# A maximum pass over 32 contraction rows, four in a row in the work list

### What is the reference?

```python
q = (dst @ Wq.T).reshape(B, T_q, H, D_K)
k = (src @ Wk.T).reshape(B, T_k, H, D_K)
v = (src @ Wv.T).reshape(B, T_k, H, D_K)
scores = jnp.einsum('bqhd,bkhd->bhqk', q, k)
scores = scores + bias[None]
scores = jnp.where(mask, scores, -1000000000.0)
attn = jax.nn.softmax(scores, axis=-1)
out = jnp.einsum('bhqk,bkhd->bqhd', attn, v).reshape(B, T_q, H * D_K)
```

### What does the change do?

Two things change. The maximum pass no longer contracts all 128 partitions (64 with high parts, 64 with low parts of the keys), but only the 32 partitions that hold the high parts of the pair's two heads; so it waits for the high parts alone, and four passes of one half lie in four different row groups. And in the list of uses, four passes are put into one slot as a group, after both key products of the chunk or after its second value product.

```diff
-            yield (j, c, "K", 0), 1.3
-            yield (j, c, "V", 0), 1.0
-            yield from (((j, c, "A", p), 0.8) for p in range(2))
-            yield (j, c, "K", 1), 1.3
-            yield from (((j, c, "A", p), 0.8) for p in range(2, 4))
+            yield [(j, c, "K", 0)], 1.3
+            yield [(j, c, "V", 0)], 1.0
+            yield [(j, c, "K", 1)], 1.3
+            yield [(j, c, "A", p) for p in range(4)], 3.2
             if len(CHUNKS[c]) > 2:
-                yield (j, c, "V", 1), 1.0
-            yield from (((j, c, "A", p), 0.8) for p in range(4, PAIRS))
-        yield from (((j, 0, "S", i), 0.6) for i in range(2))
+                yield [(j, c, "V", 1)], 1.0
+            yield [(j, c, "A", p) for p in range(4, PAIRS)], 3.2
+        yield from (([(j, 0, "S", i)], 0.6) for i in range(2))
...
-        for use, share in listed:
-            slots[NKT * (j - 1) - LEAD + int(NKT * done / whole)].append(use)
+        for group, share in listed:
+            slots[NKT * (j - 1) - LEAD + int(NKT * done / whole)].extend(group)
             done += share
...
             if i % 4 == 0:
-                pe.wait_ge(k_lo, 4 * x + 2 * (i // 4) + 2)
+                pe.wait_ge(k_hi, 4 * x + 2 * (i // 4) + 2)
                 pe.wait_ge(qh_ready, j + 1)
-            mm = pe.matmul(bank(n)[:, 0:w], qh[:, j % QR, i // 2, (i % 2) * P:(i % 2) * P + P], kHL[par][:, i // 2, k0:k0 + w],
-                           start=True, stop=True)
+            r0 = 64 * (i // 2 % 2) + 32 * (i % 2)
+            rows = slice(r0, r0 + 32)
+            mm = pe.matmul(bank(n)[:, 0:w], qh[rows, j % QR, i // 2, (i % 2) * P:(i % 2) * P + P],
+                           kHL[par][rows, i // 2, k0:k0 + w], start=True, stop=True)
```

### What does the profiler show before the change?

The page is one execution under the profiler, slowest core; times in us unless marked ns, Lnnn a source line. Parts: engine busy times, 40 slices in busy tenths (PEclk is TensorE's granted clock), DMA queues, the critical chain, the costliest instruction groups (busy, mean ns, idle before and its releaser), DMA issues. The chain is left out here.

```text
span 1488.6 us, 35201 instructions
## 1 busy us (share of the span) xinstructions
PE 1350.4 (91%) x14106; PEld 1111.3 (75%) x14106; DVE 963.5 (65%) x2488; ACT 817.7 (55%) x1493; POOL 648.4 (44%) x514
## 2 busy tenths in 40 slices
PE   4589999999999999999999977567979999999997
PEld 2478888888888888888888854235857777777775
DVE  4466665766676657666766522665876676676677
ACT  1047776667767766677677652345634444444443
POOL 1344333424333434243334001744137777777664
PEclk9789999999999999999999988798989999999999
DMA  2322332223223322332232124000010111101000
GB/s 72 108 61 71 89 79 60 71 76 93 60 71 78 90 60 71 76 86 67 71 77 76 36 67 176 1 1 1 1 57 9 49 57 57 57 1 58 1 0 29
DMA packets 69761, 86.48 MB, mean 58 GB/s; under 512 B 18800, under 2 KB 57312, under 8 KB 68192
## 3 DMA queue, kind: packets, MB, share of 16 engines
q1 hardware_dynamic: 69600, 84.25, 20.2%
HBM read 54.85 MB, written 3.15 MB: 39 GB/s over the span
## 5 line engine op out<-in xcount | busy, mean ns | idle before, releaser
L502 ACT ACTIVATE pT<-ps,mcols 128x512 f32<-128x512 f32 (+1 forms) x416 | 311.6, 775 | 111.5 <-PE ps L439 73.2
L558 POOL TENSOR_TENSOR cL<-ctx,cH 128x512 fp32r<-128x512 f32 (+1 forms) x64 | 122.1, 1908 | 512.5 <-ACT cH L463 429.9
L521 DVE CUSTOM_DVE_ANT_0 ps<-ps,mneg 128x512 f32<-128x512 f32 (+1 forms) x384 | 235.1, 644 | 55.4 <-PE ps L406 51.4
L514 DVE TENSOR_TENSOR kHL<-ps,kHL 64x512 fp32r<-64x512 f32 (+2 forms) x256 | 146.6, 573 | 167.1 <-ACT kHL L476 162.7
L438 PE MATMUL ps<-qh,kHL 128*128 128x256 f32 (+1 forms) x832 | 219.1, 286 | 0.0
L439 PE MATMUL ps<-q,k 128*128 128x256 f32 (+1 forms) x832 | 214.6, 281 | 0.0
L1408 ACT ACTIVATE f_part<-f_psU,f_gate 128x256 f32<-128x256 f32 x256 | 107.3, 471 | 162.3 <-PE f_psU L1526 162.3
L406 PE MATMUL ps<-kHL,qh 128*128 128x512 f32 (+2 forms) x512 | 181.3, 384 | 10.9 <-POOL qh L581 5.0
L1367 POOL TENSOR_TENSOR f_acc<-f_acc,f_part 128x512 f32<-128x512 f32 x128 | 165.3, 1291 | 31.4 <-ACT f_part L1408 31.2
L476 ACT ACTIVATE kHL<-ps 64x512 fp32r<-64x512 f32 (+2 forms) x256 | 127.3, 497 | 70.8 <-PE ps L393 66.3
L1425 DVE SCALAR_TENSOR_TENSOR f_vh<-f_psV,f_gate,f_vh 128x128 f32<-128x128 f32 x448 | 155.0, 346 | 7.4 <-PE f_psV L1498 0.5
(11 more groups left out here) (207 smaller groups left out, 2928.6 us busy)
## 6 DMA issues: line engine op xcount, KB each, us to landing
k<-kHL SPq DMA_DIRECT2D x192, 128.0 KB, 2.4
ctx<-in_ctxT SPq DMA_DIRECT2D x32, 512.0 KB, 4.2
vraw<-in_vw SPq DMA_DIRECT2D x8, 1024.0 KB, 5.2
oraw<-in_ow SPq DMA_DIRECT2D x8, 1024.0 KB, 7.2
ctx<-in_ctxT SPq DMA_DIRECT2D x16, 321.0 KB, 3.5
ctx<-in_ctxT SPq DMA_DIRECT2D x16, 256.0 KB, 4.0
m<-in_mask SPq DMA_DIRECT2D x16, 200.1 KB, 3.9
q_store<-qD SPq DMA_DIRECT2D x1, 2048.0 KB, 6.4
```

Source lines behind the costliest of these rows:

```text
L502: act.activation(pT[0:kw, g % PTR, c], psS[0:kw, u % 3, :], ACT.Exp, bias=s["mcols"][0:kw, 1, t, b:b + 1], scale=s["mcols"][0:kw, 0, t, b: ...
L514: v.tensor_tensor(kHL[par][other, 2 * i + g, k0:k0 + w], bank(n)[rows, 0:w], kHL[par][rows, 2 * i + g, k0:k0 + w].bitcast(F32), ALU.subtra ...
L521: v.tensor_tensor_reduce(bank(n)[:, 0:w], bank(n)[:, 0:w], bias, 1.0, -3e38, ALU.add, ALU.max, mx[:, par, i, c:c + 1]).then_inc(maxed, 1)
```

### What were the times without the change?

| What | Before |
|---|---|
| median of three runs | 1490.87 us |
| the profiled execution, its own time | 1490.38 us |
| its span in the trace | 1488.6 us |
| TensorE, matmul busy | 1350.4 us (91%), 14106 matmuls |
| TensorE, weight loads busy | 1111.3 us (75%) |
| VectorE busy | 963.5 us (65%) |
| ScalarE busy | 817.7 us (55%) |
| GpSimd busy | 648.4 us (44%) |
| maximum pass, matmuls (L406) | 512, 181.3 us busy |

### Did it help?

The edit cost 10.6% of the run time.

The changed kernel takes 1651.76 us (median of four runs, 1644.06 to 1655.92) against 1492.32 us before: a ratio of 1.106 with a 95% interval of 1.101 to 1.111, 159 us more. The change touches only the cross attention; from its last reciprocal to the end both traces take 608 us.

The account below looks back on a forecast made before the run. The prediction took TensorE's stream in the cross attention as the bound: 1490.9 us, less 16 for overlapping pairs, plus 41 for changes of array shape and 3 for a bank wait, about 1519 us, range 1472 to 1545 us.

Parts of the forecast that it names:

- TensorE sets the pace: In the cross attention TensorE is busy 49.08 of 50 us, VectorE 33.02, ScalarE 34.78 and GpSimd 18.93 us.
- a pass of 32 rows alone saves nothing: On TensorE a 32-row maximum pass still streams all columns: 0.23 us for 512, 0.11 us for 256.
- only neighbouring pairs overlap: In TensorE's loop, eight pairs a batch each save one pass: 1.44 us a batch, 23 us in 16 batches.
- Changes of shape: TensorE's array switching row shape: about four more per half chunk, 512 in all, at 0.08 us each, adding 41 us.
- 16 us for the pairs: Saving from overlapping neighbouring passes on TensorE: 23 us with perfect overlap, counted as 16 us with the weight loads.
- The fourth pass waits for the key's bank: Bank of the key product just before it; VectorE's subtractions take 2 x 0.57 us, mostly covered by scores and values: 3 us.
- The clock of 1.00: TensorE's granted clock in a typical 50 us of the cross attention, read from the profile before the change.

### Why was the prediction right and where it was wrong?

The forecast was slower, by 28 us to 1519 us (range 1472 to 1545); measured were 1651.76 us, 159 us slower. The direction held, the size did not, and the largest part of the loss was not in the sum.

**The main cause.** Of the 159 us, 81 come from one collision that the regrouping made: VectorE's reciprocal for the denominators (1.76 us, once a batch) now stands ahead of the first group of four maximum passes of 512 columns. TensorE waits for it and for the maximum behind it, and its clock then falls to the lower level, in about half of the batches for 12 us and more. With only that work moved two slots later, and the output product that needs it three, the changed kernel took 1570.6 us, 81 us less, and the mean granted clock over 700 us of the cross attention rose from 0.91 to 0.99; the same move in the kernel before changed nothing (1493.6 against 1492.5 us). The waits themselves are the smaller part: in the whole trace 9.0 us for the reciprocal and 8.9 us for the maximum behind it, some 18 us. The other some 63 us are an estimate by difference for the low clock. The mean clocks of the two whole traces, 0.917 over 1654.1 us and 0.957 over 1568.3 us, bear it out: they put 275 and 135 us at half clock, and 140 us more of that cost up to 70 us. In the new order with passes over all 128 rows the same move gave 36 us and not 81; there the waits were no shorter, but behind them the clock was back within 4 us. What in the narrow passes holds the clock down stays open.

**The rest** follows from the two kernels with the reciprocal out of the way. The new order with passes over all 128 rows took 1532.95 us: 40 us for the new order without that collision. TensorE was idle 30.8 us of 700 (700 - 669.20) there and 13.95 us (700 - 686.05) before; over 16 batches that is about half of the 40; how the rest splits was not separated. Passes over 32 rows in the same order took 1570.6 us: 38 us more, the net of dearer narrow passes and less idle time (18.4 of 700 us instead of 30.8).

Point by point:

- *TensorE sets the pace, and a pass of 32 rows alone saves nothing.* Right, and too mild: a lone narrow pass of 512 columns between full matmuls costs 0.37 us more.
- *TensorE's loop puts scores and the value pass in between the four passes of a group, so only neighbouring pairs overlap, two pairs of them in the chunk of 256 columns.* Right in the main: two neighbours took 0.43 us, no more than one. In the chunk of 256 columns all eight passes share a slot, and the loop leaves them as two, two and four. With the loop's cuts taken out, four passes of 512 columns took 0.47 us where their banks were free.
- *Changes of shape, 512 of some 0.08 us, 41 us, less 16 us for the pairs.* Right in kind, too small: net 38 us instead of 25. The count was high: in the order of TensorE's loop the changes rise from 414 to 846, by 432. One change into and one out of a lone pass cost 0.37 us together, not 0.16. The price was read at the value pass, whose leaving shows only 0.1 us on the next matmul. In the order of before, where more passes stand alone (297 instead of 180 of the 512), the narrow pass by itself cost 76 us (1567.6 us).
- *The fourth pass waits for the key's bank; scores and values cover that, 3 us.* This is the step that failed most. It looked at one bank and one pair of subtractions. In VectorE's own queue the reciprocal stood between that subtraction and the maxima, and four maxima now came at once: with the order alone changed, the kernel took 1568.9 us, 78 us more, where this step had 3; moving the reciprocal took 36 of them away.
- *The clock of 1.00 was taken as given.* It held in an order in which TensorE was idle 13.95 of 700 us. The changed kernel had 0.91 there, and no term stood for the loss.

The order alone cost 78 us and the narrow pass alone 76 us, together 154, close to the 159 measured. That is no proof of two separate costs: in the new order narrow passes cost 83 us with the reciprocal in the way and 38 us without, and the mean clock there is 0.91 with them against 0.98 without: part of the 83 is a clock that stays low for longer.

### What carries over to other kernels?

In these runs narrow passes of 512 columns saved TensorE time only in a block of four with all banks free: 0.47 us against 0.92. A pair takes 0.43 us and 0.18 us of changes around it, against 0.46, and no kernel here became faster by them. Before grouping work of a busy engine, follow the queue of the engine that empties its banks, and look for the longest instruction that will now stand ahead of the group; here it cost nothing to move in the kernel before. And when TensorE is the limit, count a wait of a microsecond in its stream as more than a microsecond, because the clock behind it can fall.

### What did the runs show of the hardware?

- The granted clock fell to 0.50 around waits as short as 0.50 and 0.63 us with one narrow pass between them, and around 1.29 and 0.63 us with one full pass between them. In about half of the batches of the changed kernel it also fell behind a single wait of 0.39 us that followed narrow passes.
- What followed decided how long it stayed there: with full passes it was back within 4 us; with narrow passes among the work it was back as soon in some batches and stayed low for 12 us more in others, while TensorE was busy without a break.
- Narrow passes without the long waits left the mean clock at 1.00 over 700 us, with one low stretch of less than 4 us.
- Leaving the narrow shape is dearer than entering it: 0.19 us on the pass, at 256 as at 512 columns, and 0.10 us on the next full matmul, against 0.08 us on the way in.
